# A windowed-attention layer: query projection in PSUM, a quarter of the score products on GpSimd, next keys projected inside the av stage

## The chip, the cores and the metric

The kernel runs on one core of a Trainium2 chip. The metric is device time: 939.24 us before, the median of three runs (936.9 to 941.38). One core has five engines with queues of their own: TensorE (PE in the rows, its weight loads PEld), VectorE (DVE), ScalarE (ACT), GpSimd (POOL) and SyncE (SP), which issues the loads and stores here. They are ordered among each other only by semaphores.

## The reference, cut to what matters

Two layers over x (32, 64, 512), each attention with a gated residual and then a feed-forward net with a gated residual. The change touches the first layer alone. There, with the normalised x as input and the context as source of keys and values:

```python
q = Wq x + bq;  k = Wk ctx + bk;  v = Wv ctx + bv          # (4-D: b, 64 channels, 512 positions)
k, v = pad(k, 8 left, 7 right), pad(v, ...)                # window of 16 positions
dots[h, t, w] = sum_d q[h, d, t] * k[h, d, t + w] / sqrt(8)  # 8 heads of 8 channels
out[h, d, t]  = sum_w softmax_w(dots)[h, t, w] * v[h, d, t + w]
x = x + tanh(g0) * (Wo out + bo)
x = x + tanh(g1) * moe(layernorm(x))     # 16 experts, two of them each token, and one shared
```

The second layer (attention over channels in 8 heads, and a linear layer with weights from a table) isn't changed.

## The kernel before

x is held in SBUF as 16 row tiles, each 128 rows (two batches of 64 channels) by 512 positions. First a loop over the 16 tiles (turns) does the attention of the first layer, the router and the shared part of the feed-forward net; then come the sorting of tokens by expert, a stage of 47 expert tiles, and 16 turns of the second layer. Each engine has its own turn function, an order written out by hand.

One turn i of the first loop does the attention of tile i, and beside it the residual, the norm, the router and the first half of the shared net of tile i - 1, and the second half (down) of tile i - 2.

- The scores are elementwise products of q with k shifted by w, for 16 shifts, summed over the 8 channels of a head by a matrix multiply. The products lie in three slots of SBUF, zr, of four shifts each. VectorE makes them in six steps (`qk`, L755; steps of 1024 and 2048 columns, QK_STEPS, L52). TensorE sums them in four groups of four shifts (`scores`, L1181) into two banks of PSUM.
- The softmax runs on VectorE (maximum L771, difference L773, sum L777, normalising L785) and ScalarE (exponential L591). Between its steps VectorE does the next tile's statistics (`start`) and the router and gate steps of tile i - 1 (`gate_in`, L858, and `up_in`, L865, which waits for the whole of gate_up).
- TensorE spreads the weights over the channels (`spread_round`, four rounds), VectorE multiplies them with v (`av`, eight steps, L795), GpSimd adds halves of the first six products (`add_pairs`, L421), and TensorE projects and sums them (`out_step`, eight steps). The residual and GpSimd's square root (`root`, L411 and L414) follow in the next turn.
- Projections: of v at the turn's start, of k (`project_k`) for the next tile between turning x2 and the router, and of q (`project_q`) for the next tile ahead of the first spreading. They use banks 6 and 7 (RBANK, RBANK + 1), which the out_steps then sum into. ScalarE copies both to SBUF (`copy_k`, `copy_q`). Bank 1 holds the second half of gate_up, and two of the spreading rounds use it.

GpSimd's order in a turn: root of the residual's norm, root of the next tile's norm, six pair additions, the feed-forward addition to X (`add_ffn`), counting of experts (`count`).

In the program's names of the rows, zr lies in w_exp; q, k_pad, v_pad and the small tiles lie in work; ps is PSUM. Nearly all of TensorE's rows have the line of a helper, L1159; its parts are told apart by operands and shape: the products' sums are `ps<-w_exp,work` with 128x256, spreading `ps<-work` with 128x256, out_steps `ps<-w_exp,w_att`, gate_up `ps<-work,w_shared`, down `ps<-w_shared,work`. One f32 matrix multiply shows as two instructions.

## Time and profile before

| | |
|---|---|
| median of three runs | 939.24 us |
| the profiled execution | 934.92 us |
| its span, first to last instruction | 933.1 us |
| TensorE busy | 807.6 us (87%) |
| VectorE busy | 757.6 us (81%) |
| GpSimd busy | 380.2 us (41%) |
| ScalarE busy | 258.5 us (28%) |
| mean granted TensorE clock | 0.965 of full speed |

The first loop fills the first 542 us of the span. Shares over the whole span mix it with the later stages, so the loop is read by turns. Times in rows are microseconds from the span's start. TensorE's matrix multiplies are pipelined and their ends are modelled; a group's stated length reaches a little into the next group.

### The profile page before, as it was taken

What the parts mean: (1) busy time and instruction counts of PE and PEld (TensorE: products, weight loads), DVE (VectorE), ACT (ScalarE), POOL (GpSimd) and SP (SyncE); (2) the same over time, 40 slices, a digit from 0 to 9 for tenths busy, and PEclk for the clock granted to TensorE, in tenths of its full rate; (3) what the DMA queues carried; (4) which work ended last, traced back from release to release, by engine and by line L of the source; (5) the groups of instructions that cost most, each with busy time, mean ns of one, the idle gap of its engine ahead of it and who ended that gap; (6) DMA issues with size and microseconds to landing.
All of it is one profiled execution on the core that took longest, in us unless ns stands there. A gap on an engine that the chain in (4) does not pass through costs nothing.

```text
span 933.1 us, 19115 instructions
## 1 busy us (share of the span) xinstructions
PE 807.6 (87%) x7137; PEld 516.2 (55%) x7137; DVE 757.6 (81%) x1078; ACT 258.5 (28%) x469; POOL 380.2 (41%) x394
## 2 busy tenths in 40 slices
PE   5679889889899988988998886999999469999986
PEld 1355565466455556646545563777777345555553
DVE  5789988999988999989999865588884277888883
ACT  1111212112112121211212111444444234544452
POOL 2323522542541553354154244366652244444421
PEclk9799999999989999999999997999999779999999
DMA  7012102101102110100000043555454332333310
GB/s 238 3 67 69 50 19 67 56 11 67 67 0 67 67 41 26 67 31 2 34 22 0 13 149 96 158 161 166 158 162 139 118 104 80 103 90 100 92 45 34
DMA packets 32077, 71.01 MB, mean 76 GB/s; under 512 B 6128, under 2 KB 6256, under 8 KB 31792
## 3 DMA queue, kind: packets, MB, share of 16 engines
q1 hardware_dynamic: 25424, 49.88, 15.3%
q0 software_dynamic: 6320, 20.71, 8.0%
q8 instruction: 20, 0.33, 0.1%
q14 instruction: 9, 0.07, 0.0%
q10 hardware_dynamic: 304, 0.01, 0.0%
HBM read 49.88 MB, written 20.71 MB: 76 GB/s over the span
## 4 chain that ended last, share of the span: by engine, by line
PE 44%; DVE 29%; POOL 12%; issue 8%; ACT 5%; DVEq 1%; DMA 1%; POOLq 0%; another core or an unknown queue 0%; ACTq 0%
PE ps L1159 38%; POOL w_exp L421 7%; PE ps L1163 5%; DVE w_exp L795 4%; DVE stats L726 3%; POOL rstd L414 2%; DVE X L1063 2%; DVE ps L773 2%; DVE work L771 2%; ACT ps L591 2%; POOL veps L411 2%; DVE w_exp L765 2%; DVE X L805 1%; ACT work L579 1%; DVE work L865 1%
## 5 line engine op out<-in xcount | busy, mean ns | idle before, releaser
L1159 PE MATMUL ps<-w_exp,work 128*32 128x256 f32 (+1 forms) x1494 | 202.9, 403 | 8.5 <-DVE w_exp L765 8.0
L421 POOL TENSOR_TENSOR w_exp<-w_exp 128x512 f32<-128x512 f32 x96 | 119.8, 1271 | 156.2 <-DVE w_exp L795 155.1
L795 DVE TENSOR_TENSOR w_exp<-ps,work 128x1024 f32<-128x1024 f32 x128 | 150.6, 1218 | 17.0 <-PE ps L1159 13.4
L765 DVE TENSOR_TENSOR w_exp<-work 128x1024 f32<-128x1024 f32 (+1 forms) x96 | 148.2, 1586 | 5.2 <-ACT work L558 5.2
L1159 PEld LDWEIGHTS ps<-w_exp,work 128*32 128x32 f32 (+1 forms) x1494 | 112.6, 135 | 59.5 <-DVE w_exp L765 33.8
L1159 PE MATMUL ps<-work 32*128 32x256 f32 (+1 forms) x1152 | 96.4, 410 | 40.9 <-DVE w_exp L795 36.4
L411 POOL TENSOR_SCALAR veps<-mv 128x1 f32<-128x1 f32 x64 | 26.0, 407 | 242.0 <-DVE mv L731 241.9
L1159 PE MATMUL ps<-w_exp,w_att 64*64 64x256 f32 (+1 forms) x1312 | 106.1, 404 | 20.7 <-ACT w_exp L698 11.5
L1159 PEld LDWEIGHTS ps<-work,w_shared 128*128 128x128 f32 x1024 | 116.7, 192 | 12.4 <-issue 12.4
L1159 PE MATMUL ps<-work,w_shared 128*128 128x128 f32 x1024 | 122.8, 278 | 0.0
L1159 PEld LDWEIGHTS ps<-work 32*128 32x128 f32 (+1 forms) x1152 | 66.3, 198 | 88.8 <-issue 55.7
L492 POOL DMA_INDIRECT work<-x_rows,work x47 | 78.9, 1679 | 65.4 <-PE ps L1163 58.9
L1159 PE MATMUL ps<-w_exp 64*64 64x64 f32 (+1 forms) x1152 | 82.9, 273 | 6.4 <-ACT w_exp L688 2.6
L1159 PEld LDWEIGHTS ps<-w_exp,w_att 64*64 64x64 f32 (+1 forms) x1312 | 48.8, 137 | 61.5 <-issue 25.6
L579 ACT ACTIVATE work<-ps,gbias,gates 64x512 f32<-64x512 f32 x32 | 24.8, 774 | 207.2 <-PE ps L1159 206.8
L1159 PEld LDWEIGHTS ps<-w_exp 64*64 64x64 f32 (+1 forms) x1152 | 42.1, 147 | 53.2 <-issue 49.9
L1159 PE MATMUL ps<-w_shared,work 128*128 128x512 f32 x128 | 60.9, 619 | 0.8 <-DVE work L865 0.8
L1159 PE MATMUL ps<-ctx_t,w_att 128*128 128x512 f32 x96 | 53.1, 635 | 1.9 <-ACT work L619 1.3
L414 POOL TENSOR_TENSOR rstd<-veps,consts 128x1 f32<-128x1 f32 x64 | 47.9, 748 | 12.9 <-POOL veps L411 12.9
L997 DVE SCALAR_TENSOR_TENSOR work<-work,ps 128x128 f32<-128x128 f32 x47 | 13.6, 289 | 46.6 <-ACT work L664 46.6
L1163 PEld LDWEIGHTS ps<-ident,work 128*128 128x128 f32 x252 | 30.4, 143 | 37.8 <-issue 25.3
L726 DVE BATCH_NORM_STATS2 stats<-X 128x6 f32 (+1 forms) x64 | 44.3, 692 | 7.3 <-DVE X L1098 2.9
(148 smaller groups left out, 1032.0 us busy)
## 6 DMA issues: line engine op xcount, KB each, us to landing
y_slots<-work SPq DMA_DIRECT2D x47, 256.0 KB, 2.4
ctx_t<-in_ctx SPq DMA_DIRECT2D x32, 256.0 KB, 2.6
w_exp<-in_w_gu SPq DMA_DIRECT2D x16, 512.0 KB, 3.7
X<-in_x SPq DMA_DIRECT2D x16, 256.0 KB, 4.0
w_exp<-in_w_dn SPq DMA_DIRECT2D x16, 256.0 KB, 4.3
x_rows<-work SPq DMA_DIRECT2D x16, 256.0 KB, 2.0
out<-w_exp SPq DMA_DIRECT2D x16, 256.0 KB, 2.0
w_shared<-in_w_sgu SPq DMA_DIRECT2D x1, 2048.0 KB, 9.4
```

The costliest lines, as they stand in the source:

```text
L411: pool.tensor_scalar(veps[:, :], mv[:, 1:2], EPS, None, ALU.add).then_inc(s.veps_ready, 1)
L414: pool.tensor_tensor(rstd[:, :], veps[:, :], consts[:, 0:1], ALU.pow).then_inc(s.rstd_ready, 1)
L421: pool.tensor_tensor(z[:, 0:SLOT // 4], z[:, 0:SLOT // 4], z[:, SLOT // 4:SLOT // 2], ALU.add).then_inc(s.pairs_added, 1)
L492: pool.indirect_dma_start(out=xg[u], out_offset=None, in_=x2_rows, in_offset=bass.IndirectOffsetOnAxis(ap=ids[:, t:t + 1], axis=0)).then_i ...
L579: sc.activation(xo2[other], ps[rows, RBANK + 1, :], ACT.Identity, bias=gbias[rows, 0:1], scale=gates[rows, 0:1]).then_inc(s.xo2_ready, 1)
L591: sc.activation(ps[:, SBANK:SBANK + 2, :], ps[:, SBANK:SBANK + 2, :], ACT.Exp, scale=HD ** -0.5).then_inc(s.exp_done, 1)
L726: dve.bn_stats(stats[:, :], src).then_inc(s.halves_ready, 1)
L765: dve.tensor_tensor(zr[slot][:, at * T:(at + nw) * T].rearrange("p (w t) -> p w t", w=nw), q.unsqueeze(1).broadcast_to([P, nw, T]), window ...
L771: dve.tensor_reduce(smax, sv.rearrange("p w t -> p t w"), AX.X, ALU.max).then_inc(s.a_link, 1)
L795: dve.tensor_tensor(half_slot(n).rearrange("p (w c t) -> p c w t", w=GW, c=4), ps[:, bank:bank + 2, :].rearrange("p b (h w t) -> p (b h) w ...
L1159: return pe.matmul(out, lhsT, rhs, start=start, stop=stop, **kw)
L1163: ins = pe.transpose(out[:, j * P:(j + 1) * P], src[:, j * P:(j + 1) * P], ident[:, :])
```

## The change

The query projection goes to bank 1 (QBANK). VectorE's products read it there, with the bias added in the same instruction, in place of the copy in SBUF. The copy is still made, for GpSimd, and VectorE still waits for it. GpSimd makes the four products of group 2 (shifts 8 to 11) into slot 2 (`multiply_windows`) at the start of its turn; VectorE makes the other twelve in five steps, and the fourth group of products now lies in slot 0. TensorE projects the next keys right after the first spreading round; a new semaphore (r_free, from ScalarE behind its key copy) holds out_step 0 until that bank is read. It projects the next queries ahead of out_step 5, once six av products are made. gate_up no longer starts ahead of scores 3. On GpSimd add_ffn moves ahead of the second root, behind a wait for the second norm, and count moves ahead of the pair additions.

TensorE in the loop, from turning x2 (`ps<-ident,work`) to the spreading; before:

```order
L1163 MATMUL ps<-ident,work 128x128 [waits b_normed]
L1163 MATMUL ps<-ident,work 128x128 x3
L1173 ISA
L1175 REGISTER_ALU [waits ctx_loaded]
L1159 MATMUL ps<-ctx_t,w_att 128x512 [waits xo2_ready]
L1279 REGISTER_ALU
L1159 MATMUL ps<-work 128x16 [waits x2T_ready,v_copied]
L1159 MATMUL ps<-work 128x16 x3
L1159 MATMUL ps<-w_exp,work 32x256 [waits qk_done]
L1159 MATMUL ps<-w_exp,work 32x256 x7
L1159 MATMUL ps<-work,w_shared 128x128 [waits xffn_ready]
L1159 MATMUL ps<-work,w_shared 128x128 x3
```

And after, from the third group of scores to gate_up:

```order
L1204 ISA [waits pool_qk_done]
L1177 MATMUL ps<-w_exp,work 32x256 x8
L1181 MATMUL ps<-ident,work 128x128 [waits b_normed]
L1181 MATMUL ps<-ident,work 128x128 x3
L1304 REGISTER_ALU
L1177 MATMUL ps<-work 128x16 [waits x2T_ready,v_copied]
L1177 MATMUL ps<-work 128x16 x3
L1208 ISA [waits qk_done]
L1177 MATMUL ps<-w_exp,work 32x256 x8
L1177 MATMUL ps<-work,w_shared 128x128 [waits xffn_ready]
L1177 MATMUL ps<-work,w_shared 128x128 x31
```

The third group of scores moved ahead of turning x2, the key projection (`ps<-ctx_t,w_att`) is gone from between x2 and the router (`128x16`), and the first gate_up unit no longer stands ahead of the last scores.

TensorE in the av stage, from the last scores on, before:

```order
L1159 MATMUL ps<-work,w_shared 128x128 x28
L1159 MATMUL ps<-xn,w_att 128x512 [waits r_read,a_normed]
L1227 ISA [waits p_ready]
L1159 MATMUL ps<-work 128x256 x8
L1159 MATMUL ps<-work 128x256 [waits av_read,k_copied,q_copied]
L1159 MATMUL ps<-work 128x256 x7
L1159 MATMUL ps<-w_exp,w_att 64x256 [waits pairs_added]
...
L1159 MATMUL ps<-w_exp,w_att 64x256 x3
L1209 ISA [waits pairs_added]
L1159 MATMUL ps<-w_exp,w_att 64x256 x4
```

And after:

```order
L1177 MATMUL ps<-work,w_shared 128x128 x31
L1250 ISA [waits p_ready]
L1177 MATMUL ps<-work 128x256 x8
L1192 ISA
L1194 REGISTER_ALU [waits ctx_loaded]
L1177 MATMUL ps<-ctx_t,w_att 128x512 [waits xo2_ready]
L1177 MATMUL ps<-work 128x256 [waits av_read]
L1177 MATMUL ps<-work 128x256 x7
L1260 ISA [waits r_free]
...
L1177 MATMUL ps<-xn,w_att 128x512 [waits av_read,a_normed]
L1232 ISA [waits pairs_added]
L1177 MATMUL ps<-w_exp,w_att 64x256 x4
```

The query projection (`ps<-xn,w_att`) moved from ahead of the spreading to ahead of the last pair's out_step, and the key projection now follows the first spreading round.

GpSimd's loop body, before:

```order
L410 ISA [waits stats_ready]
L411 TENSOR_SCALAR veps<-mv 128x1
...
L421 TENSOR_TENSOR w_exp<-w_exp 128x512 [waits av_read] x6
L425 REGISTER_ALU
L426 ISA [waits xffn_ready]
L426 TENSOR_TENSOR X<-X,work 128x512
L432 ISA [waits routed]
...
L433 TENSOR_TENSOR xo<-xo,onehot 128x16
...
L437 TENSOR_TENSOR xo<-xo,onehot 128x16
```

And after:

```order
L449 ISA [waits k_copied,q_copied]
L452 TENSOR_TENSOR w_exp<-work 128x512 [waits w_done]
L452 TENSOR_TENSOR w_exp<-work 128x512 x3
L413 ISA [waits stats_ready]
...
L428 REGISTER_ALU [waits b_normed]
L429 ISA [waits xffn_ready]
L429 TENSOR_TENSOR X<-X,work 128x512
...
L436 TENSOR_TENSOR xo<-xo,onehot 128x16
...
L440 TENSOR_TENSOR xo<-xo,onehot 128x16
L424 TENSOR_TENSOR w_exp<-w_exp 128x512 [waits av_read] x6
```

Four multiplies stand at the head of the body, ahead of the first root; the pair additions now stand last, behind the feed-forward addition and the counting.

The diff, without the list of semaphore names (r_free and pool_qk_done are new):

```diff
--- before.py
+++ after.py
@@ -49,8 +49,11 @@
 CT = 64
 CHUNKS = T // CT
 STEPS, ROUNDS = 8, 4
-QK_STEPS = ((0, 0, 2, 0), (0, 2, 2, 2), (1, 0, 2, 4), (1, 2, 2, 6), (2, 0, 4, 8), (0, 0, 4, 12))
-QK_OF_GROUP = 2, 4, 5, 6
+QK_STEPS = ((0, 0, 2, 0), (0, 2, 2, 2), (1, 0, 2, 4), (1, 2, 2, 6), (0, 0, 4, 12))
+QK_OF_GROUP = 2, 4, 0, 5
+SLOT_OF_GROUP = 0, 1, 2, 0
+POOL_GROUP, POOL_SLOT = 2, 2
+QBANK = 1
 SBANK, RBANK, PB_BANKS = 4, 6, 6
 AV_SLOTS = (1, 0), (1, 1), (2, 0), (2, 1), (0, 0), (0, 1), (1, 0), (1, 1)
 GW = 4
...
@@ -437,16 +440,29 @@
                 pool.tensor_tensor(counts[:, bass.ds(i + 1, 1), :], counts[:, bass.ds(i + 1, 1), :],
                                    onehot[:, bass.ds(i, 1), 1, :], ALU.add).then_inc(s.counted, 1)
 
+            def multiply_windows(i):
+
+                z = zr[POOL_SLOT]
+                pool.wait_ge(s.q_copied, i + 1)
+                pool.wait_ge(s.k_copied, i + 1)
+                if later(i):
+                    pool.wait_ge(s.w_done, STEPS * i - 4)
+                for n in range(GW):
+                    at = POOL_GROUP * GW + n
+                    pool.tensor_tensor(z[:, n * T:(n + 1) * T], q, k_pad[:, at:at + T], ALU.mult).then_inc(s.pool_qk_done, 1)
+
             def turn(i, before2=True, before=True, after=True):
+                multiply_windows(i)
                 if before:
                     root()
+                if before2:
+                    pool.wait_ge(s.b_normed, i)
+                    add_ffn(i - 2)
                 if after:
                     root()
-                add_pairs()
-                if before2:
-                    add_ffn(i - 2)
                 if before:
                     count(i - 1)
+                add_pairs()
 
             root()
             turn(0, before2=False, before=False)
@@ -555,7 +571,7 @@
 
             def copy_q(i):
                 sc.wait_ge(s.q_projected, i + 1)
-                sc.activation(q, ps[:, RBANK, :], ACT.Identity, bias=bias_att[:, 0:1]).then_inc(s.q_copied, 1)
+                sc.activation(q, ps[:, QBANK, :], ACT.Identity, bias=bias_att[:, 0:1]).then_inc(s.q_copied, 1)
 
             def copy_k(i):
                 sc.wait_ge(s.k_projected, i + 1)
@@ -609,6 +625,8 @@
                     gate(i - 1)
                 if after:
                     copy_k(i + 1)
+                    sc.wait_ge(s.k_copied, i + 2)
+                    sc.sem_inc(s.r_free, 1)
                     copy_q(i + 1)
 
             sc.wait_ge(s.iota_done, 4)
@@ -760,11 +778,11 @@
                     dve.wait_ge(s.w_done, STEPS * i - 2)
                 if n == 2 and later(i):
                     dve.wait_ge(s.w_done, STEPS * i)
-                if n == 5:
+                if n == 4:
                     dve.wait_ge(s.d_done, 4 * i + 1)
-                dve.tensor_tensor(zr[slot][:, at * T:(at + nw) * T].rearrange("p (w t) -> p w t", w=nw),
-                                  q.unsqueeze(1).broadcast_to([P, nw, T]), windows(k_pad, w, nw, 1, T),
-                                  ALU.mult).then_inc(s.qk_done, 1)
+                dve.scalar_tensor_tensor(zr[slot][:, at * T:(at + nw) * T].rearrange("p (w t) -> p w t", w=nw),
+                                         ps[:, QBANK, :].unsqueeze(1).broadcast_to([P, nw, T]), bias_att[:, 0:1],
+                                         windows(k_pad, w, nw, 1, T), ALU.add, ALU.mult).then_inc(s.qk_done, 1)
 
             def scores_max(i):
                 dve.wait_ge(s.d_done, 4 * (i + 1))
@@ -1164,10 +1182,11 @@
                 ins.then_inc(done, 1)
 
             def project_q(i):
+
                 pe.wait_ge(s.a_normed, i + 1)
-                if later(i, 2):
-                    pe.wait_ge(s.r_read, i - 1)
-                mm(ps[:, RBANK, :], w_att[:, 0, :], xn[:, :]).then_inc(s.q_projected, 1)
+                if later(i):
+                    pe.wait_ge(s.av_read, STEPS - 2)
+                mm(ps[:, QBANK, :], w_att[:, 0, :], xn[:, :]).then_inc(s.q_projected, 1)
 
             def project_k(i):
                 pe.wait_ge(s.ctx_loaded, 16 * (i + 1))
@@ -1180,10 +1199,14 @@
 
             def scores(i, g):
 
-                pe.wait_ge(s.qk_done, QK_OF_GROUP[g])
+                if g == POOL_GROUP:
+                    pe.wait_ge(s.pool_qk_done, GW)
+                    pe.sem_clear(s.pool_qk_done)
+                else:
+                    pe.wait_ge(s.qk_done, QK_OF_GROUP[g])
                 if g == 3:
                     pe.sem_clear(s.qk_done)
-                slot = zr[g % 3].rearrange("p (w t) -> p w t", w=GW)
+                slot = zr[SLOT_OF_GROUP[g]].rearrange("p (w t) -> p w t", w=GW)
                 for f in range(2):
                     for c in range(4):
                         at = (2 * c + f) * CT
@@ -1227,12 +1250,16 @@
                 pe.sem_clear(s.p_ready)
                 spread_round(0)
                 if after:
-                    pe.wait_ge(s.q_copied, i + 2)
-                    pe.wait_ge(s.k_copied, i + 2)
+                    project_k(i + 1)
                 for m in range(1, ROUNDS):
                     pe.wait_ge(s.av_read, 2 * m - 1)
                     spread_round(m)
                     for n in ((0,), (1, 2), (3, 4, 5, 6, 7))[m - 1]:
+                        if n == 0 and after:
+                            pe.wait_ge(s.r_free, 1)
+                            pe.sem_clear(s.r_free)
+                        if n == PAIRED - 1 and after:
+                            project_q(i + 1)
                         out_step(n)
 
             def turn_x2(i):
@@ -1271,24 +1298,17 @@
                     for f in range(4):
                         down(i - 2, f)
                 scores(i, 1)
+                scores(i, 2)
                 if before:
                     turn_x2(i - 1)
-                if after:
-                    project_k(i + 1)
-                if before:
                     pe.wait_ge(s.v_copied, i + 1)
                     route(i - 1)
-                scores(i, 2)
-                if before:
-                    gate_up(i - 1, 0, 0)
                 scores(i, 3)
                 if before:
-                    for f in range(1, 4):
+                    for f in range(4):
                         gate_up(i - 1, 0, f)
                     for f in range(4):
                         gate_up(i - 1, 1, f)
-                if after:
-                    project_q(i + 1)
                 outputs(i, after)
 
             project_q(0)
```

## Rows read from the trace of the kernel before

**Rows 1.** Timeline of ScalarE: start, us, operation; the exponential, once a turn.

```profile
226.78 1.01 ACT L591 ACTIVATE ps<-ps 128x1024 f32<-128x1024 f32 x1 [6.87 <-DVE ps L773]
259.55 1.01 ACT L591 ACTIVATE ps<-ps 128x1024 f32<-128x1024 f32 x1 [6.87 <-DVE ps L773]
294.52 1.01 ACT L591 ACTIVATE ps<-ps 128x1024 f32<-128x1024 f32 x1 [6.87 <-DVE ps L773]
```

**Rows 2.** Busy time by stretch: length, PE, PEld, DVE, ACT, POOL, granted clock, DMA.

```profile
209.18:241.95 32.77, 29.32 (x302) 18.25 (x305) 30.09 (x40) 6.30 (x9) 13.96 (x14) 1.00 0.14 48
241.95:274.72 32.77, 30.36 (x278) 18.89 (x281) 28.50 (x38) 6.30 (x9) 13.00 (x13) 0.91 0.14 48
...
373.03:405.80 32.77, 30.01 (x294) 18.24 (x286) 29.16 (x39) 6.30 (x9) 13.35 (x13) 0.95 0.14 48
```

**Rows 3.** Timeline of VectorE, one turn; in brackets idle time before, and releaser.

```profile
209.85 2.51 DVE L765 TENSOR_TENSOR w_exp<-work 128x1024 f32<-128x1024 f32 x2
...
213.19 0.69 DVE L805 TENSOR_TENSOR X<-X,work 128x512 f32 x1 [0.16 <-ACT work L579]
...
214.95 2.33 DVE L765 TENSOR_TENSOR w_exp<-work 128x1024 f32<-128x1024 f32 x2
218.02 0.55 DVE L743 TENSOR_SCALAR work<-X,mv,rstd 128x512 f32 x1 [0.75 <-POOL rstd L414]
...
224.25 1.23 DVE L771 TENSOR_REDUCE work<-ps 128x64 f32<-128x1024 f32 x1 [0.30 <-PE ps L1159]
...
231.28 0.68 DVE L865 SCALAR_TENSOR_TENSOR work<-work,ps 128x512 f32<-128x512 f32 x1
...
232.80 2.35 DVE L795 TENSOR_TENSOR w_exp<-ps,work 128x1024 f32<-128x1024 f32 x2
```

**Rows 4.** Timeline of TensorE, the same turn; the last row is of the last turn.

```profile
218.62 0.66 PE L1163 MATMUL ps<-ident,work 128*128 128x128 f32 x4 [0.22 <-DVE work L743]
...
223.12 1.07 PE L1159 MATMUL ps<-w_exp,work 128*32 128x256 f32 x16
224.12 6.52 PE L1159 MATMUL ps<-work,w_shared 128*128 128x128 f32 x56
230.48 1.02 PE L1159 MATMUL ps<-xn,w_att 128*128 128x512 f32 x2
...
234.16 1.15 PE L1159 MATMUL ps<-work 32*128 32x256 f32 x16 [1.50 <-DVE w_exp L795]
...
240.22 1.09 PE L1159 MATMUL ps<-w_exp,w_att 64*64 64x256 f32 x16
241.82 2.39 PE L1159 MATMUL ps<-w_exp,w_att 64*64 64x256 f32 x40 [0.51 <-POOL w_exp L421]
...
518.06 1.04 PE L1159 MATMUL ps<-work 128*128 128x16 f32 x8 [0.78 <-ACT work L554]
```

**Rows 5.** Timeline of VectorE, the next turn's first product alone.

```profile
242.62 1.35 DVE L765 TENSOR_TENSOR w_exp<-work 128x1024 f32<-128x1024 f32 x1
```

**Rows 6.** Timeline of ScalarE, the copy of q.

```profile
231.54 0.69 ACT L558 ACTIVATE work<-ps,bias_att 128x512 f32<-128x512 f32 x1 [2.67 <-PE ps L1159]
```

**Rows 7.** Groups by form, expert stage: busy us, mean ns, idle before.

```profile
L1038 DVE SCALAR_TENSOR_TENSOR w_shared<-w_shared,work 128x2048 f32<-128x2048 f32 x16 | 37.6, 2351 | 0.0
L1044 DVE TENSOR_TENSOR work<-work,w_shared 128x2048 f32<-128x2048 f32 x16 | 36.5, 2284 | 0.0
```

**Rows 8.** Timeline of GpSimd, the same turn and the start of the next.

```profile
215.22 1.00 POOL L411 TENSOR_SCALAR veps<-mv 128x1 f32<-128x1 f32 x1 [2.77 <-DVE mv L731]
...
224.14 0.22 POOL L411 TENSOR_SCALAR veps<-mv 128x1 f32<-128x1 f32 x1 [6.44 <-DVE mv L731]
...
234.10 7.57 POOL L421 TENSOR_TENSOR w_exp<-w_exp 128x512 f32<-128x512 f32 x6 [8.90 <-DVE w_exp L795]
241.61 1.28 POOL L426 TENSOR_TENSOR X<-X,work 128x512 f32 x1
242.84 1.22 POOL L433 TENSOR_TENSOR xo<-xo,onehot  x1
```

More of the change, by code:

```diff
@@ L227, in build @@
                 late_loaded
-                heads_done heads_turned spread_ready q_projected k_projected v_projected q_copied k_copied v_copied
-                qk_done d_done diff_read exp_done p_ready bc_done av_read pairs_added w_done r_read xo2_ready x1_done
+                heads_done heads_turned spread_ready q_projected k_projected v_projected r_free q_copied k_copied v_copied
+                qk_done pool_qk_done d_done diff_read exp_done p_ready bc_done av_read pairs_added w_done r_read xo2_ready x1_done
                 x1_ready a_link x2_stored x2_turned x2T_ready logits_done logits_read r_link routed gated g_done u_done
```

## The prediction

> **What bounds the kernel now.** I read the turn lengths first. Layer 0's attention with its shared feed-forward net runs in 16 turns of one row tile, and the exponential comes once a turn: from 226.78 to 259.55 is 32.77 us, and most turns have that length; from there to 294.52 is 34.97 us [rows 1]. After the first, three turns are long: this one, an earlier one like it, and a later one half as long. In the stretches around this one and the last, TensorE's granted clock averages 0.91 and 0.95 of full speed, where most show 1.00 [rows 2]. If the clock stands at half for part of the turn, 0.91 means 5.9 us of it; it costs 34.97 - 32.77 = 2.2 us, so some 5.4 us over the three (2.2 + 2.2 + 1, an estimate).
>
> Then the engines in one undisturbed turn, T = 209.85, when VectorE starts the first product. VectorE's rows follow each other with almost no idle time: 0.16 us ahead of L805, 0.75 ahead of L743, 0.30 ahead of the maximum [rows 3]. TensorE waits 1.50 us for the first av product and 0.51 us for GpSimd's last pair [rows 4]. So VectorE bounds the turn, but TensorE has some 29 of 32.8 us busy [rows 2], and takes over as soon as VectorE gets shorter by more than about a microsecond. I therefore follow one closed chain over the turn and not the busy shares.
>
> The chain before, in four pieces: av start (232.80) to the next first product (242.62): 9.82. First product to the end of the fourth (214.95 + 2.33 = 217.28): 7.43. From there to the end of gate_up (224.12 + 6.52 = 230.64): 13.36. From there to av (232.80): 2.16, of which up_in and what follows it up to av take 232.80 - 231.28 = 1.52 and the rest is hidden under the softmax. Sum 32.77 [rows 3 to 5].
>
> **The change, part by part.**
>
> *Tail: the new projection.* The query projection goes from ahead of the spreading to between out_step 4 and out_step 5. out_step 4 ends at 240.22 + 1.09 = 241.31, which is 8.51 after av starts; the projection takes 1.02 [rows 4]; ScalarE's copy 0.69, and it began 0.04 after the projection before [rows 6]. VectorE still waits for that copy, though it now reads PSUM itself. With 0.07 of overlap on TensorE and 0.15 to get an instruction going behind two waits: 8.51 + 0.95 + 0.04 + 0.69 + 0.15 = 10.34 against 9.82: **+0.52**. The av products end earlier, so they are no cover. Out_steps 5 to 7 come 0.4 later, but ScalarE's swapped residual is needed only 3.3 after the first product, which is itself later: no cost. Bounds: +0.3 (no dispatch time) to +0.7.
>
> *Front: products from PSUM.* Form and operands are new. The nearest rows are a tensor_tensor with 2048 columns, 2284 ns, and a scalar_tensor_tensor with a scalar from a column, 2351 ns [rows 7]: +0.06 for each product; two of the four are hidden under the wait for the residual, +0.12 is left. From below: nothing, if PSUM reading pays for the scalar.
>
> *GpSimd's four multiplies.* Six additions of the same size took 7.57, so 1.26 each and 5.05 for four [rows 8]. They start with the first product and run beside VectorE. GpSimd's operations stretch beside products with two SBUF inputs: 1.00 against 0.22 us for the same small op, and 1.22 for a 16-column one, which ended when the product did; in return a product that began while GpSimd was adding took 1.35 and ended 1.08 after that addition [rows 5, 8]. So one waits for the other's whole instruction. Beside the av products, which read PSUM and SBUF, the additions keep their 1.26, and I expect the new products to be like these. What still reads two SBUF tensors is L805 (X + xo2), at T + 3.3. The third multiply runs then, to T + 3.85: L805 ends at 4.45 and not at 4.0: **+0.46** (0 to +0.5). Then the last multiply ends at about 5.7, and the root for this residual at 6.9, no longer stretched; the fourth product ends at 7.95, so the 0.75 wait ahead of L743 goes. Front together: 7.43 + 0.46 + 0.12 - 0.04 (earlier residual) = 7.97: **+0.54**. Were a multiply as slow as 2 us, its result would still be there for scores 2 at 9.0, but the root would come too late by 2.
>
> The Trainium skill (GPSIMD Engine Reference, 4.1 Engine selection) sends two-input elementwise work to VectorE, as about twice as slow on GpSimd. The trace agrees: 4 x 1.26 = 5.05 against 2.28 for the same columns; by the rule alone, with the work on the path, each turn would lose 2.8 us, 39 us in all, but by the rows only the 0.46 lies on it.
>
> *Middle: TensorE's order.* From the fourth product: 0.05, scores 1 and 2 at 1.00 each, turning x2 0.66, then a wait of 0.77 for ScalarE's copy of it, which the key projection covered before (the last turn has no key projection and shows 0.78 [rows 4]), the router 0.97, scores 3 1.00, eight gate_up units at 6.36 / 7 = 0.909 = 7.27, and 0.16 to the last end: 12.88 against 13.36: **-0.48**. The key projection (1.02) goes into the 1.50 us wait for the first av product; its copy frees the bank 1.4 after av starts, out_step 0 needs it at 2.6, so the new wait there (all of the output projection is queued behind it) costs nothing. Nor does the wait for GpSimd's products, with 3 us to spare.
>
> *End of the middle.* gate_up now ends late enough that up_in waits for it: 0.05 + 1.52 = 1.57 against 2.16: **-0.59**. VectorE's own work between (one product of 2.28 less) would have allowed an earlier softmax; it idles 1.8 us ahead of the maximum instead.
>
> *GpSimd's new order.* Counting goes ahead of the pair additions: two 16-column ops, done 0.8 after av starts, before the first pair at 1.3. The feed-forward addition moves beside the last product, under VectorE's wait. No DMA is moved.
>
> Sum for a steady turn: +0.52 + 0.54 - 0.48 - 0.59 = -0.01, over 14 turns nothing. The first turn has no feed-forward net: 2.28 of product goes, 0.3 for scalars, 0.5 for the tail and 0.4 for the key projection come: -1. The last has no tail: -0.5. The clock: each fall is preceded by TensorE's long wait at the start of the av stage, which the key projection fills to two thirds, and the projection takes the 0.51 too; new waits of 0.7 ahead of scores 1 and 0.8 ahead of the router arise. I take 3 of the 5.4 us as saved (bounds 0 and 5.4, and a loss if the new waits do the same). Sum -4.5.
>
> The profiled execution took 934.92 us (span 933.1); 934.92 - 4.5 = 930.4. The median of the runs is 939.24, 0.46% above it: **934.7 us**.
>
> **Rivals.** *The same:* the clock falls as often, only elsewhere. For it: the total idle time of TensorE stays the same, since the turn does. -1.5: 937.7.
>
> *More gain:* GpSimd's multiplies don't hold up L805, or lie so that it falls between two. For it: only one product was seen to wait, by 0.11. 14 x 0.46 = 6.4 more: 928.3.
>
> *Slower:* at L805 GpSimd's queue takes the port for its last multiply ahead of the waiting addition. Place: T + 3.85 in every turn; price another 1.26 on the fourth product, from which the chain hangs, 14 x 1.26 = 17.6: 934.7 + 17.7 = 952.4. It decides when L805 takes over 1.5 us. Against it: at 242.84 GpSimd's next op was ready as its addition ended, and the waiting product went first [rows 5, 8]. The Trainium skill (SBUF — State Buffer, Who interferes with whom) says only that whichever issues first has the shared pair for the whole instruction; that fits the rows and leaves the handover open, which is why this stays a case.
>
> *The change doesn't do what it says:* the scalar column counts as a second SBUF input and the new products alternate with the multiplies: up to three waits of 1.26 in the front, 14 x 3.8 = 53: 988.
>
> **Chances.** Forecast 0.42, the same 0.25, more gain 0.17, slower 0.11, not what it says 0.05. What a measurement can tell here is 0.5%, 4.7 us; the forecast stands right at that bound and falls to faster in slightly more than half of its chance. Faster 0.45, same 0.37, slower 0.18. The range takes in the gain and the same with their spread, 924 to 945; the two slower cases lie outside. The forecast's own range is 929 to 940.
>
> **What would show it.** Right: the exponentials stand 32.7 +- 0.3 apart in steady turns; the first product starts 10.3 after av, behind ScalarE's copy; L805 takes about 1.15; VectorE idles nearly 2 us ahead of the maximum; fewer turns below 0.95 clock. Wrong: products over 1.4 us, multiplies over 1.4, TensorE waiting for GpSimd at scores 2, steady turns under 32.2 or over 33.2.

## The result, and the profile after

The changed kernel takes **923.58 us** (median of 4 runs, 921.26 to 925.05), the kernel before 940.31 in the same comparison (4 runs, 936.9 to 942.07): a ratio of 0.9833, 95% interval 0.9804 to 0.9862. A later comparison with more runs gave 923.42 (6) against 937.88 (16), 0.9831 [0.9800, 0.9862]. 934.7 was forecast, in a range of 924 to 945: the direction was right, but over two thirds of the gain were not seen, and the time lies just below the range.

The forecast was that steady turns keep their length and the clock falls somewhat less. Both came out otherwise. ScalarE's timeline after, with the exponential of three turns in a row (start, duration, operation, in brackets the idle time before and its releaser; the code of ScalarE, VectorE and TensorE stands 16 to 18 lines further down than before, GpSimd's 3):

```profile
222.27 1.01 ACT L607 ACTIVATE ps<-ps 128x1024 f32<-128x1024 f32 x1 [4.78 <-DVE ps L791]
...
254.45 1.01 ACT L607 ACTIVATE ps<-ps 128x1024 f32<-128x1024 f32 x1 [4.78 <-DVE ps L791]
...
286.64 1.01 ACT L607 ACTIVATE ps<-ps 128x1024 f32<-128x1024 f32 x1 [4.77 <-DVE ps L791]
```

The distances are 32.18 and 32.19, where [rows 1] have 32.77 and 34.97. From the second turn to the last no distance lies outside 32.12 to 32.19: no turn is long any more. The same turn by stretch (length; busy time of PE, PEld, DVE, ACT, POOL with the number of instructions; granted clock; DMA share; GB/s), beside [rows 2]:

```profile
206.82:239.01 32.19, 29.36 (x306) 18.27 (x302) 28.11 (x39) 6.50 (x9) 15.86 (x17) 1.00 0.15 49
```

TensorE's work is what it was (29.32 before), VectorE's is 1.98 less, and GpSimd's 1.90 more.

VectorE after, from the first product (L783, before L765) over one turn to the next first product, answering to [rows 3]:

```profile
206.81 2.48 DVE L783 SCALAR_TENSOR_TENSOR w_exp<-ps,bias_att,work 128x1024 f32<-128x1024 f32 x2 [0.53 <-ACT work L574]
...
210.08 0.69 DVE L823 TENSOR_TENSOR X<-X,work 128x512 f32 x1
...
211.84 2.44 DVE L783 SCALAR_TENSOR_TENSOR w_exp<-ps,bias_att,work 128x1024 f32<-128x1024 f32 x2
...
219.74 1.23 DVE L789 TENSOR_REDUCE work<-ps 128x64 f32<-128x1024 f32 x1 [1.77 <-PE ps L1177]
...
227.12 0.69 DVE L883 SCALAR_TENSOR_TENSOR work<-work,ps 128x512 f32<-128x512 f32 x1 [0.27 <-PE ps L1177]
...
228.65 9.82 DVE L813 TENSOR_TENSOR w_exp<-ps,work 128x1024 f32<-128x1024 f32 x8
239.01 2.48 DVE L783 SCALAR_TENSOR_TENSOR w_exp<-ps,bias_att,work 128x1024 f32<-128x1024 f32 x2 [0.53 <-ACT work L574]
```

GpSimd's four multiplies in that turn:

```profile
206.84 1.28 POOL L452 TENSOR_TENSOR w_exp<-work 128x512 f32<-128x512 f32 x1 [1.59 <-ACT work L574]
208.07 1.09 POOL L452 TENSOR_TENSOR w_exp<-work 128x512 f32<-128x512 f32 x1
...
209.12 1.09 POOL L452 TENSOR_TENSOR w_exp<-work 128x512 f32<-128x512 f32 x1
...
210.17 1.73 POOL L452 TENSOR_TENSOR w_exp<-work 128x512 f32<-128x512 f32 x1
```

And TensorE, answering to [rows 4]:

```profile
217.64 1.04 PE L1177 MATMUL ps<-work 128*128 128x16 f32 x8 [0.78 <-ACT work L570]
...
219.60 7.41 PE L1177 MATMUL ps<-work,w_shared 128*128 128x128 f32 x64
...
228.08 1.12 PE L1177 MATMUL ps<-ctx_t,w_att 128*128 128x512 f32 x2
229.93 1.15 PE L1177 MATMUL ps<-work 32*128 32x256 f32 x16 [0.72 <-DVE w_exp L813]
...
237.01 1.13 PE L1177 MATMUL ps<-xn,w_att 128*128 128x512 f32 x2
```

The waits moved as foreseen: 0.78 us ahead of the router where the key projection stood, 0.72 in place of 1.50 for the first av product, 1.77 of idle VectorE ahead of the maximum, and up_in (L883) now waits 0.27 for gate_up. One row is not as foreseen: the residual addition L823 (before L805, forecast at 1.15) takes 0.69, and GpSimd's fourth multiply is stretched instead, to 1.73.

The same chain as in the prediction, per steady turn in us:

| piece | before | forecast | after | from the rows above |
|---|---|---|---|---|
| av start to first product | 9.82 | 10.34 | 10.36 | 239.01 - 228.65 |
| first product to end of the fourth | 7.43 | 7.97 | 7.47 | 211.84 + 2.44 - 206.81 |
| to the end of gate_up | 13.36 | 12.88 | 12.73 | 219.60 + 7.41 - 214.28 |
| to av | 2.16 | 1.57 | 1.64 | 228.65 - 227.01 |
| turn | 32.77 | 32.76 | 32.2 | |

The two profiled executions differ by 9.8 us of span (933.1 to 923.3). Fourteen turns shorter by 0.58 are 8.1; the three long turns, longer by 2.2, 2.2 and 1.0, give 5.4. Against that the first distance between exponentials grew by 1.4 (35.28 to 36.66), and what follows the last exponential by 3.1 (408.3 to 411.4; TensorE's granted clock over that stretch averages 0.95 after and 0.96 before); the first exponential came 0.7 earlier.

### The profile page after: what moved, and what is told of

Read it like the earlier page. It is cut to its first block, busy times and chain, and to the rows that moved or that the text cites. A ratio compares the mean times of both kernels' runs of the same rounds, so it can differ in the third digit from the quotient of the medians.

```text
span 923.3 us, 19225 instructions
## 1 busy us (share of the span) xinstructions
PE 803.7 (87%) x7137; PEld 514.6 (56%) x7137; DVE 727.5 (79%) x1062; ACT 261.4 (28%) x469; POOL 419.9 (45%) x458
## 4 chain that ended last, share of the span: by engine, by line
PE 58%; DVE 29%; issue 6%; ACT 4%; POOL 1%; DMA 1%; DVEq 1%; POOLq 0%; ACTq 0%
PE ps L1177 53%; DVE w_exp L783 7%; DVE w_exp L813 6%; PE ps L1181 5%; DVE stats L744 3%; DVE X L1081 2%; DVE X L823 1%; DVE X L819 1%; ACT work L574 1%; ACT work L570 1%; ACT w_exp L716 1%; DVE w_exp L1132 1%; DVE w_exp L1142 1%; DMA w_exp<-y_slots,slot_of 1%; DVE w_exp L1138 1%
## 5 line engine op out<-in xcount | busy, mean ns | idle before, releaser
L1177 PEld LDWEIGHTS ps<-w_exp,work 128*32 128x32 f32 (+1 forms) x1494 | 115.0, 138 | 64.8 <-DVE w_exp L783 37.1
L1177 PE MATMUL ps<-work 32*128 32x256 f32 (+1 forms) x1152 | 92.8, 396 | 43.9 <-DVE w_exp L813 24.7
L783 DVE SCALAR_TENSOR_TENSOR w_exp<-ps,bias_att,work 128x1024 f32<-128x1024 f32 (+1 forms) x80 | 116.1, 1486 | 12.9 <-ACT work L574 12.9
L1177 PE MATMUL ps<-work,w_shared 128*128 128x128 f32 x1024 | 118.8, 277 | 0.0
L1177 PE MATMUL ps<-w_exp,w_att 64*64 64x256 f32 (+1 forms) x1312 | 103.3, 395 | 14.8 <-ACT w_exp L716 11.5
L1177 PEld LDWEIGHTS ps<-work 32*128 32x128 f32 (+1 forms) x1152 | 63.5, 190 | 80.4 <-DVE w_exp L813 53.1
L452 POOL TENSOR_TENSOR w_exp<-work 128x512 f32<-128x512 f32 x64 | 80.0, 1285 | 29.7 <-ACT work L574 29.7
L436 POOL TENSOR_TENSOR xo<-xo,onehot (+1 forms) x15 | 3.3, 218 | 151.9 <-DVE onehot L871 151.9
L414 POOL TENSOR_SCALAR veps<-mv 128x1 f32<-128x1 f32 x64 | 14.4, 224 | 118.8 <-DVE mv L749 118.8
L1015 DVE SCALAR_TENSOR_TENSOR work<-work,ps 128x128 f32<-128x128 f32 x47 | 13.6, 289 | 46.5 <-ACT work L682 46.5
```

The costliest lines, as they stand in the source:

```text
L414: pool.tensor_scalar(veps[:, :], mv[:, 1:2], EPS, None, ALU.add).then_inc(s.veps_ready, 1)
L452: pool.tensor_tensor(z[:, n * T:(n + 1) * T], q, k_pad[:, at:at + T], ALU.mult).then_inc(s.pool_qk_done, 1)
L783: dve.scalar_tensor_tensor(zr[slot][:, at * T:(at + nw) * T].rearrange("p (w t) -> p w t", w=nw), ps[:, QBANK, :].unsqueeze(1).broadcast_t ...
L1015: dve.scalar_tensor_tensor(th2[b], th2[b], 1.0, ps[:, 2 + b, 0:EI], ALU.add, ALU.mult).then_inc(S_(f"act2_ready{b}"), 1)
L1177: return pe.matmul(out, lhsT, rhs, start=start, stop=stop, **kw)
```

## The experiments

### What shortens a steady turn

**GpSimd shifted by half a multiply.** If the multiplies' phase against L823 is what the forecast missed, moving them must bring the forecast time back. Against after:

```diff
 in multiply_windows, after multiply n
+        if n == 0:
+            pool.memset(work[:, used[1]:used[1] + T], 0.0)
```

> The changed kernel with a write of 512 columns to unused SBUF (about 0.54 us) between GpSimd's first and second multiply. Theory (phase: the third multiply ends 0.01 us before the residual's second addition needs the port, so a shift makes that addition wait): the addition takes 1.2 us or a little more in place of 0.69, the fourth product ends 0.5 us later, turns of 32.6 to 32.8, 7 to 8 us over the changed kernel. Rival (that addition is never held; in the second turn its 1.80 us had another cause): the addition stays at 0.69 and the time within 1.5 us of the changed kernel.

Measured 932.11 us, ratio to before 0.9935 [0.9910, 0.9960]; steady turns 32.65, 0.46 longer than after; 8.7 us over after. GpSimd, then VectorE, in one turn of it:

```profile
206.23 1.28 POOL L452 TENSOR_TENSOR w_exp<-work 128x512 f32<-128x512 f32 x1 [1.59 <-ACT work L576]
207.45 0.53 POOL L454 MEMSET work<- 128x512 f32 x1
207.93 1.09 POOL L452 TENSOR_TENSOR w_exp<-work 128x512 f32<-128x512 f32 x1
208.99 1.09 POOL L452 TENSOR_TENSOR w_exp<-work 128x512 f32<-128x512 f32 x1
210.03 1.73 POOL L452 TENSOR_TENSOR w_exp<-work 128x512 f32<-128x512 f32 x1
```

```profile
209.47 1.16 DVE L825 TENSOR_TENSOR X<-X,work 128x512 f32 x1
```

L825 is after's L823: 1.16 where it was 0.69. It starts in the middle of the third multiply, waits for its end (208.99 + 1.09 = 210.08), and then goes ahead of the fourth, which is stretched to 1.73. The first product of this turn starts at 206.21, so the third multiply ends 3.87 behind it, where the forecast had 3.85. This is the forecast's front, made by a shift of 0.53 us. The phase was the error.

**The products read q from SBUF again.** Against after, in VectorE's score products:

```diff
-  dve.scalar_tensor_tensor(..., ps[:, QBANK, :]..., bias_att[:, 0:1], windows(...), ALU.add, ALU.mult)
+  dve.tensor_tensor(..., q.unsqueeze(1)..., windows(...), ALU.mult)
```

> The changed kernel with VectorE's products reading the copy of q in SBUF, as before the change; GpSimd still multiplies beside them. Theory (a VectorE instruction with two SBUF tensors and a GpSimd instruction wait for each other whole): products and multiplies alternate, the fourth product ends 1.8 us later after the first's start (9.3 instead of 7.46), GpSimd's root later still; +1.5 to +2.2 us a turn, 944 to 954. Rival (the operand's place does not matter, reading PSUM only saves the copy): within 3 us of the changed kernel, 921 to 927.

Measured 955.23 us, ratio 1.0183 [1.0143, 1.0224]; turns 34.03. VectorE and GpSimd at the same moment of a turn:

```profile
220.66 3.44 DVE L783 TENSOR_TENSOR w_exp<-work 128x1024 f32<-128x1024 f32 x2 [0.52 <-ACT work L574]
```

```profile
220.70 2.32 POOL L452 TENSOR_TENSOR w_exp<-work 128x512 f32<-128x512 f32 x1 [1.59 <-ACT work L574]
```

The first multiply, issued 0.04 behind the first product, waits for all of it (2.32 in place of 1.28), and the pair of products takes 3.44, not 2.48. It is not the form of the instruction: the same pair took 2.51 in before, with no multiply beside it [rows 3]. The Trainium skill (SBUF — State Buffer, Who interferes with whom) says that a VectorE instruction with two SBUF inputs contends with a GpSimd instruction that reads SBUF, and that one with at most one SBUF input does not, VectorE's two-port modes aside. By that rule, the traces agree: 3.44 here, 2.48 with q in PSUM.

**VectorE makes all sixteen, from PSUM.** Against after: QK_STEPS gets back its group `(2, 0, 4, 8)`, and GpSimd's turn begins without

```diff
-        multiply_windows(i)
```

> The changed kernel with VectorE making all sixteen products from PSUM and GpSimd none. Theory (the changed order of TensorE has the third group of scores ahead of turning x2, so VectorE's extra product of 2.34 us moves onto TensorE's chain): scores 3 about 2.0 us later, turns of 34.0 to 34.4, 948 to 956, slower than before. Rival (GpSimd's share only fills VectorE's new idle time of 1.8 us): +0.5 us a turn, 928 to 933.

Measured 955.41 us, ratio 1.0188 [1.0148, 1.0227]; turns 34.04. TensorE in one turn:

```profile
262.70 1.07 PE L1176 MATMUL ps<-w_exp,work 128*32 128x256 f32 x16 [1.65 <-DVE w_exp L782]
263.70 0.66 PE L1180 MATMUL ps<-ident,work 128*128 128x128 f32 x4
265.13 1.04 PE L1176 MATMUL ps<-work 128*128 128x16 f32 x8 [0.78 <-ACT work L569]
```

TensorE waits 1.65 us for VectorE's product ahead of scores 2, and everything behind it comes 1.85 later. So with TensorE's new order neither half alone gains: without PSUM the two engines alternate, without GpSimd VectorE is on the path, and each costs 1.84 to 1.85 us a turn. Either half with the old order was not run.

**An addition in the place of GpSimd's multiply.** The second and third multiply took 1.09 us, not the 1.26 of a pair addition [rows 8]. The edit against after; a quarter of the scores are then made from sums and not from products:

```diff
-  ... ALU.mult)
+  ... ALU.add)
```

> The changed kernel with GpSimd adding q and k where it multiplied them (a quarter of the scores are then sums of sums, not of products), to see why a multiply takes 1.05 to 1.09 us undisturbed and an addition of a pair 1.25. If the arithmetic makes the difference, these additions take 1.25 each and the residual's second addition waits for one: 1.0 to 1.2 us for it and turns of 32.6. If the operands make it (two sources and another target, where the pair additions work in place in one slot), 1.05 to 1.09 and turns of 32.19.

One run: 923.95 us, turns 32.19. GpSimd's multiplies and pair additions in after, then the additions in their place here (duration in ns, min/median/max; first and last start):

```profile
L452 POOL TENSOR_TENSOR w_exp<-work x64: 1085/1184/1749, 12.5 to 499.8; 128x512 f32<-128x512 f32 x64
L424 POOL TENSOR_TENSOR w_exp<-w_exp x96: 1263/1273/1289, 32.5 to 526.6; 128x512 f32<-128x512 f32 x96
```

```profile
L452 POOL TENSOR_TENSOR w_exp<-work x64: 1086/1182/1747, 12.7 to 498.5; 128x512 f32<-128x512 f32 x64
```

The arithmetic makes no difference (1086 against 1085). What is left is where the operands and the target lie, or what VectorE does beside: pair additions read one slot twice and write into it (1263), the multiplies read two other tensors. The operands alone don't settle it: the first of the four multiplies shown above took 1.28 with operands and target apart. Which of these it is stays open.

### What takes the clock's falls away

**The key projection alone, behind the first spreading.** My theory was that it fills TensorE's wait at the start of the av stage, and that the falls go with that wait. Against before:

```diff
-        project_k(i + 1)          # between turn_x2 and route
         spread_round(0)
+        project_k(i + 1)
+        pe.wait_ge(s.r_free, 1); pe.sem_clear(s.r_free)   # ahead of out_step(0)
```

The diff is shortened: ScalarE also copies q ahead of k here, releases out_step 0 behind both copies, and TensorE's old waits for the two copies go.

> The kernel before with one part of the change alone: the key projection behind the first spreading round, with the wait for its copy ahead of out_step 0. Theory (TensorE's clock falls because of its wait at the start of the av stage, and the key projection fills that): steady turns stay at 32.7 to 32.8 us, since VectorE bounds them, and the falls inside the loop go: 5 to 9 us less than before, ratio 0.990 to 0.995, no turn of 34 us or more after the second. Rival (the falls went for another reason, the shorter turn or the other waits): turns of 35 us stay, ratio 0.998 to 1.002.

Measured 948.08 us, ratio 1.0104 [1.0063, 1.0144]: 1% slower, clear of the noise. The theory fell. Steady turns are short (32.69 to 32.73), but 9 of 14 took 34.2 to 34.3. TensorE in such a turn, and the clock (seventh number of a stretch) over the same time:

```profile
186.84 0.66 PE L1166 MATMUL ps<-ident,work 128*128 128x128 f32 x4 [0.22 <-DVE work L746]
188.28 1.04 PE L1162 MATMUL ps<-work 128*128 128x16 f32 x8 [0.78 <-ACT work L554]
...
190.52 2.08 PE L1162 MATMUL ps<-work,w_shared 128*128 128x128 f32 x8
```

```profile
188.00:189.00 1.00, 0.72 (x7) 0.76 (x7) 1.00 (x2) 0.13 (x1) 0.00 (x0) 1.00 0.52 197
189.00:190.00 1.00, 1.00 (x19) 0.63 (x18) 1.00 (x1) 0.00 (x0) 0.00 (x0) 0.95 0.00 0
190.00:191.00 1.00, 1.00 (x10) 0.48 (x3) 1.00 (x1) 0.00 (x0) 0.00 (x0) 0.50 0.00 0
```

The clock falls to half (1.2 GHz) about 1.6 us behind the end of the new wait for x2's copy (188.28), a wait that the key projection covered before; a gate_up unit takes 2.08 there, where seven take 6.52 in [rows 4]. The falls now begin behind the wait that the move laid open.

**That wait filled again.** Against k_alone, the last down multiplication goes between turning x2 and the router, and ScalarE copies x2 ahead of the feed-forward output:

```diff
-        for f in range(4): down(i - 2, f)
+        for f in range(3): down(i - 2, f)
         turn_x2(i - 1)
+        down(i - 2, 3)
```

> The kernel before with the key projection behind the first spreading round, and with the last of the four down multiplies moved from ahead of scores 1 to behind turning x2, where it covers the 0.78 us wait for x2's copy (ScalarE copies x2 ahead of the feed-forward output). TensorE's waiting in the middle then stands as one wait of about 1.1 us ahead of scores 1 and 0.2 ahead of turning x2. Theory (the clock falls after a cluster of waits, in whichever stretch of the turn it lies): falls in many turns still, now beginning at scores 1 to the router, 940 to 950. Rival (the wait for x2's copy, with the small router multiplies behind it, is what it takes): no falls from the third turn on, turns of 32.7, 929 to 934.

Measured 934.59 us (10 runs) against 937.01, ratio 0.9972 [0.9947, 0.9997]. From the third distance between exponentials on all are 32.62 to 32.70, the second is 32.86: no falls there, as the rival had it.

```profile
217.20 1.07 PE L1162 MATMUL ps<-w_exp,work 128*32 128x256 f32 x16 [1.05 <-DVE w_exp L768]
218.49 0.66 PE L1166 MATMUL ps<-ident,work 128*128 128x128 f32 x4 [0.22 <-DVE work L746]
218.98 1.02 PE L1162 MATMUL ps<-w_shared,work 128*128 128x512 f32 x2
219.92 1.04 PE L1162 MATMUL ps<-work 128*128 128x16 f32 x8
```

The router has no wait left. But scores 1 wait 1.05, in the place that I had held to be part of a harmful cluster of waits, and the clock stays at 1.00 (2.4 GHz). That theory fell too. The time is higher than the turns alone would give, since the first distance is 37.49 here.

**The key projection back in its old place, all else as after.** Against after:

```diff
         turn_x2(i - 1)
+        project_k(i + 1)
...
         spread_round(0)
-        project_k(i + 1)
```

> The changed kernel with the key projection back between turning x2 and the router, all else as changed. It covers the 0.78 us wait for the copy of x2 and costs 1.02 there: +0.2 to +0.3 us a turn, 32.4 to 32.5. Theory (clock): the 1.5 us wait at the start of the av stage comes back and with it turns that are 1 to 2.2 us longer: together 6 to 12 us over the changed kernel, 930 to 936. Rival (falls have another cause): 3 to 4 us over the changed kernel and no long turn.

Measured 932.12 us (8 runs), ratio 0.9923 [0.9898, 0.9948], 8.7 over after, inside the expected 6 to 12, but not for the reasons given. Steady turns are 32.19, where 32.4 to 32.5 were expected: the projection just fits under the wait for x2's copy (124.03 is 1.43 behind turning x2, the distance of after: 217.64 - 216.20 = 1.44).

```profile
123.09 1.02 PE L1177 MATMUL ps<-ctx_t,w_att 128*128 128x512 f32 x2
124.03 1.04 PE L1177 MATMUL ps<-work 128*128 128x16 f32 x8
...
136.32 1.15 PE L1177 MATMUL ps<-work 32*128 32x256 f32 x16 [1.77 <-DVE w_exp L813]
...
138.82 2.09 PE L1177 MATMUL ps<-work 32*128 32x256 f32 x16
```

The clock (seventh number) in the stretches behind that wait:

```profile
137.00:138.00 1.00, 0.80 (x16) 0.37 (x12) 0.86 (x2) 0.00 (x0) 1.00 (x2) 0.72 0.00 0
138.00:139.00 1.00, 0.98 (x12) 0.19 (x7) 1.00 (x2) 0.00 (x0) 1.00 (x2) 0.50 0.00 0
```

The wait for av is 1.77, and in three turns the clock falls behind it: the next spreading round but one takes 2.09 where it took 1.15, and these turns 33.12 to 33.14. That is 2.8 of the 8.7 us; the rest lies ahead of the loop, in the first turn (38.33, after 36.66) and behind the loop, and what makes it stays open. That the sum came out as expected is luck.

**Both kernels once more.**

> The kernel before, once more, for a second trace of it. Theory (the clock's falls in the loop are a property of this kernel and drift with phase): steady turns of 32.77 again and two to four turns that are 1 to 2.2 us longer, at other places. Rival (the falls of the first trace were a chance event): none or one.

> The changed kernel once more, for a second trace and a closer interval. Theory: turns of 32.19 from the third to the last and no fall of the clock there; falls in the first two turns and in the second layer's last turns vary from run to run and make most of the 4 us spread. 921 to 925. Rival: falls in the loop in this run too, 926 or more.

Before, 941.6: steady turns 32.77, and again three long ones (34.98, 33.72, 34.96), in other turns than first. After, 923.42 (6 runs): all turns from the second on 32.13 to 32.20. The loop gives 13.6 us in this pair and 13.5 in the first; what else differs, 4.7 more gain here and 3.7 less there, lies in the first turn and behind the loop, where the clock differs from run to run.

### Where the next part of a turn can be had

**x2 turned ahead of scores 2.** In after the wait of 0.78 for x2's copy lies on the chain between the fourth product and gate_up. Against after:

```diff
+        turn_x2(i - 1)
         scores(i, 2)
-        turn_x2(i - 1)
```

> The changed kernel with turning x2 ahead of the third group of scores on TensorE, so that these scores fill the 0.78 us wait for ScalarE's copy of x2. Theory (TensorE's chain from the fourth product to the end of gate_up bounds the turn): turns of 31.4 to 31.6, 8 to 12 us under the changed kernel, 912 to 916. Rival (VectorE's chain bounds it, its idle time ahead of the maximum is only an effect): within 3 us of the changed kernel.

Measured **913.43 us** (912.9 to 914.57, 6 runs), ratio to before 0.9728 [0.9699, 0.9758]: the best version. Turns are 31.51, without falls.

```profile
242.31 0.66 PE L1181 MATMUL ps<-ident,work 128*128 128x128 f32 x4
242.90 1.07 PE L1177 MATMUL ps<-w_exp,work 128*32 128x256 f32 x16
243.90 1.06 PE L1177 MATMUL ps<-work 128*128 128x16 f32 x8
```

```profile
246.04 1.23 DVE L789 TENSOR_REDUCE work<-ps 128x64 f32<-128x1024 f32 x1 [1.08 <-PE ps L1177]
```

Scores 2 cover the copy, the router starts without a wait, and of VectorE's 1.77 idle ahead of the maximum 1.08 is left: 0.69 for 0.68 of turn.

**The query projection one out_step earlier.** VectorE waits 0.53 for q's copy ahead of the first product. Against x2_first, one step earlier:

```diff
-        if n == PAIRED - 1 and after:
+        if n == PAIRED - 2 and after:
```

> The kernel with x2 turned first, and the query projection one out_step earlier, ahead of out_step 4. Products and multiplies then start 0.5 us sooner and VectorE's wait of 0.53 at the turn's start goes; the out_steps end as before. Theory (the residual sets the front, and it is set by the out_steps; its second addition then falls into GpSimd's fourth multiply and waits for it): that addition takes 1.1 to 1.3 us, turns of 31.9 to 32.1, 5 to 8 us over the kernel with x2 first. Rival (VectorE's wait at the turn's start is on the path): turns of 31.0, 7 us under it.

Measured 922.47 us, ratio 0.9862 [0.9804, 0.9920]: 9 over x2_first; turns 32.30, 0.79 longer, more than the 0.4 to 0.6 expected. VectorE and GpSimd:

```profile
236.71 2.48 DVE L783 SCALAR_TENSOR_TENSOR w_exp<-ps,bias_att,work 128x1024 f32<-128x1024 f32 x2 [0.32 <-PE ps L1177]
...
240.12 1.55 DVE L823 TENSOR_TENSOR X<-X,work 128x512 f32 x1 [0.27 <-ACT work L595]
```

```profile
239.85 1.27 POOL L452 TENSOR_TENSOR w_exp<-work 128x512 f32<-128x512 f32 x1
```

VectorE reaches L823 0.27 behind the start of the fourth multiply and stands until that ends at 241.12; its own work follows. Measured from the end of L823 to the next av both kernels take 17.20 us, so the whole 0.79 lies ahead of that end. The multiplies start 0.5 sooner, as meant; the first product gains only 0.21 behind av (10.14 for 10.35), as it now waits 0.32 for TensorE.

## Why the prediction was wrong, step by step

**The step that failed** is the one on GpSimd's multiplies: "The third multiply runs then, to T + 3.85: L805 ends at 4.45 and not at 4.0: +0.46". It put the front at +0.54 where +0.04 was measured; that is 0.50 of the 0.57 us by which the forecast missed the steady turn. The price of being held was right (pool_later: 0.46 a turn); whether it was paid hung on the phase. With 1.26 for each multiply, the third would be running when VectorE gets to the addition. Measured were 1.28, 1.09 and 1.09, so the third ended at T + 3.4 (209.12 + 1.09 = 210.21). The addition began at T + 3.27 and took its plain 0.69, though the multiply ended 0.13 behind its start: where it was held, 0.54 to 0.55 of it came behind the multiply's end (pool_later, q_sooner and the second turn below), so the first 0.14 of it can pass before that end. Then the fourth multiply, begun 0.09 behind it, waited, off the path. In the second turn, where the phase is another, the fourth multiply began 0.01 ahead of the addition, and the same addition was held until it ended (46.25 + 1.27 = 47.52):

```profile
46.26 1.80 DVE L823 TENSOR_TENSOR X<-X,work 128x512 f32 x1
```

```profile
46.25 1.27 POOL L452 TENSOR_TENSOR w_exp<-work 128x512 f32<-128x512 f32 x1
```

The duration was taken from pair additions, the nearest row, and the text gave the bound (0 to +0.5) but chose the upper end. What came is the mechanism of the rival "more gain", which had 0.17; its time, 928.3, was still 4.7 too long.

**The clock**: "I take 3 of the 5.4 us as saved". All 5.4 went. That the change removes falls was right, the reason given was not enough: moving the key projection into the av wait did it together with the rest of the change, and alone brought nine falls where three had been (k_alone). Putting it back brought three (k_back), which cost some 0.95 us each.

**The median**: The forecast for the profiled execution, 930.4, missed 925.05 by 5.4. I then added 4.3, as the median of before stood above its profiled run. After's profiled run stands 1.5 above its own median. 5.4 + 4.3 + 1.5 make the 11.1 us between 934.7 and 923.58. The offset does not carry over, and it doesn't come from the falls in the loop: the two profiled runs of before, 934.92 and 941.6, agree within 0.1 us from the second exponential to the last and differ by 4.2 in the first distance (35.28 and 39.45) and by 2.5 behind the last exponential (408.3 and 410.8). The terms for the first and the last turn (-1 and -0.5) are smaller than that. The miss of 5.4 is smaller than the errors in it by luck: the loop gave 8.1 and 2.4 more than forecast, and the rest of the program 5.3 less (-1.5 forecast, +3.8 measured).

**What was right**: the tail (+0.52, measured +0.54); the end of the middle (-0.59, measured -0.52) with up_in waiting for gate_up; the 0.78 wait ahead of the router; nearly 2 us of VectorE's idle time ahead of the maximum; no wait for GpSimd ahead of scores 2. Off by little: the middle gave -0.63 in place of -0.48. No product was made to wait by GpSimd, so "it doesn't do what it says" is out, and the "slower" rival's handover did not come: in the steady turn VectorE's addition, begun 0.09 ahead of GpSimd's fourth multiply, went first.

**What stays open**: what makes the clock fall. By the averages of half-microsecond stretches it fell 1.4 to 1.7 us behind the end of a wait of 1.50 for av in before, 1.1 behind one of 1.77 in k_back, and 1.6 behind one of 0.78 for x2's copy in k_alone. But after has 0.78 at the same place and no falls, and no_pool has 1.65 and 0.78 in one turn and none either. Waits alone don't decide it, and no run here told what does. Not tried: VectorE going ahead without waiting for q's copy.

## What to carry to other kernels

Work given to GpSimd beside VectorE paid here only where VectorE's products had at most one SBUF operand: taking back either the PSUM operand or the offload cost the same 1.84 to 1.85 us a turn, with TensorE's new order kept. Where one instruction with two SBUF operands is left in the stretch, its phase against GpSimd's queue decides, here by less than a tenth of a microsecond; take both answers as cases of the forecast, and try a shift of half an instruction on the chip. Walk one closed chain over a steady turn: it shows which waits lie on it (x2_first, -0.68) and which only look like waste (q_sooner, +0.79).

## What the runs showed of the hardware

- A VectorE product with a PSUM operand and a scalar from a column costs little more than a plain one: mean 1272 ns against 1238 for 1024 columns, 2343 against 2284 for 2048 (after, before).
- GpSimd's two-input f32 instruction over 512 columns takes 1085 ns at best with operands and target apart, though the first of four took 1.28 us, and at least 1263 ns in place in one slot; multiply or add makes no difference (pool_adds, one run).
- Between VectorE's addition with two SBUF operands and GpSimd's fourth multiply, the one that began first ran through: L823 0.09 ahead took 0.69 and the multiply 1.73; L823 0.01 behind took 1.80 (second turn), 0.27 behind 1.55 (q_sooner), and the multiply 1.27.
- TensorE's clock fell in 3 of 14 turns (before, k_back), in 9 (k_alone), and in none (after, k_alone_fill, no_pool, x2_first), with nearly the same work in each.
